# Routing and scattering tokens inside the low-rank attention layer instead of after it

**Profiler page.** One profiled execution on the slowest core, in us unless ns is written; L12 is line 12 of the kernel. 1 busy time (PEld: TensorE's weight loads), 2 busy tenths in 40 slices (PEclk: granted clock), 3 DMA queues, 4 the chain that ended last, 5 costly groups with the idle time before them and its releaser, 6 DMA issues. The chain is left out here.

```text
span 4491.7 us, 84327 instructions
## 1 busy us (share of the span) xinstructions
PE 3291.8 (73%) x23624; PEld 1988.5 (44%) x23624; DVE 3271.1 (73%) x12675; ACT 2302.0 (51%) x4265; POOL 1518.8 (34%) x1262
## 2 busy tenths in 40 slices
PE   4777778998999699998999688766776666311168
PEld 1222224443677444444667455444554444211055
DVE  6999985665788565565888577699999999533254
ACT  5999993333566344443666455555555555100020
POOL 5777761000100122223444422221122112566550
PEclk9999999999999899998999899855555556555575
DMA  2000005000000000000000000000000000200026
GB/s 66 4 4 4 4 4 225 0 0 5 7 7 6 23 0 1 0 0 8 13 13 13 7 0 0 7 4 3 4 4 3 3 4 3 95 21 1 8 86 191
DMA packets 110380, 95.86 MB, mean 21 GB/s; under 512 B 64780, under 2 KB 95704, under 8 KB 107005
## 3 DMA queue, kind: packets, MB, share of 16 engines
q1 hardware_dynamic: 86654, 78.97, 6.1%
q0 software_dynamic: 14336, 10.87, 0.8%
q10 hardware_dynamic: 9216, 4.20, 0.3%
HBM read 55.57 MB, written 57.97 MB: 25 GB/s over the span
## 5 line engine op out<-in xcount | busy, mean ns | idle before, releaser
L394 PE MATMUL PS<-IDENT,a_T 128*77 128x128 f32 (+1 forms) x3584 | 616.5, 311 | 130.3 <-ACT a_Pr L524 109.1
L986 ACT ACTIVATE l_H<-l_H 128x2048 f32<-128x2048 f32 (+2 forms) x256 | 598.2, 2727 | 2.9 <-POOL l_H L1038 2.7
L394 PEld LDWEIGHTS PS<-IDENT,a_T 128*77 128x77 f32 (+1 forms) x3584 | 485.8, 171 | 224.1 <-ACT a_Pr L524 114.8
L1038 POOL TENSOR_TENSOR l_H<-l_feat,l_text 128x4096 f32<-128x4096 f32 x64 | 450.5, 7040 | 131.1 <-PE PS L942 130.5
L942 PE MATMUL PS<-l_H,l_wide 128*32 128x512 f32 (+1 forms) x2560 | 331.7, 594 | 163.2 <-ACT l_H L986 163.2
L1060 DVE TENSOR_TENSOR l_H<-PS,l_text 128x2048 f32<-128x2048 f32 (+1 forms) x192 | 411.9, 2147 | 2.1 <-ACT l_text L1013 2.1
L526 ACT ACTIVATE a_Pr<-PS 77x512 f32<-77x512 f32 (+1 forms) x640 | 375.4, 587 | 55.4 <-PE PS L394 53.1
L608 POOL TENSOR_TENSOR a_T<-a_mx,a_T 128x616 f32<-128x616 f32 x128 | 155.6, 1216 | 726.9 <-DVE a_mx L666 726.9
L409 PE MATMUL PS<-a_Pr,a_vaug 77*32 77x128 f32 (+1 forms) x7168 | 307.1, 318 | 12.5 <-issue 8.3
L1980 POOL DMA_INDIRECT expert_rows<-e3r_row,e3r_rows_at x256 | 253.0, 988 | 138.2 <-issue 89.8
L339 PE MATMUL PS<-a_kblk,a_qT 32*128 32x308 f32 (+1 forms) x2048 | 242.2, 548 | 12.5 <-ACT a_kblk L538 5.4
(11 more groups left out here) (292 smaller groups left out, 8299.2 us busy)
## 6 DMA issues: line engine op xcount, KB each, us to landing
expert_shares<-e_zero SPq DMA_DIRECT2D x16, 1024.0 KB, 22.0
e3c_four<-expert_shares SPq DMA_DIRECT2D x64, 256.0 KB, 3.2
e3x_xin<-expert_rows SPq DMA_DIRECT2D x32, 200.0 KB
expert_rows<-e_zero SPq DMA_DIRECT2D x6, 1024.0 KB, 8.7
a_cT<-in_ctxT SPq DMA_DIRECT2D x128, 38.5 KB, 1.7
X<-in_x SPq DMA_DIRECT2D x8, 512.0 KB, 7.2
e_w<-in_L_ffn_w SPq DMA_DIRECT2D x1, 4096.0 KB, 13.5
expert_rows<-e3r_row,e3r_rows_at POOLq DMA_INDIRECT x256
```

Of the source, the lines that this page charges most:

```text
L394: last = pe.transpose(PS[0:keys, 4 + g % 2, j * S:(j + 1) * S], T[:, u, c:c + keys], m.IDENT[:, :])
L986: act.activation(cells, cells, ACT.Tanh).then_inc(q[f"tanh{part}"], 1)
L1038: pool.tensor_tensor(H[:, a, lo * S:hi * S].rearrange("p (t f) -> p t f", f=S), bcast(feat[:, a, :], 1, hi - lo), bcast(text[:, a, lo:hi], ...
```

**Starting point.**

| what | value |
|---|---|
| time, median of 3 runs (lowest to highest) | 4488.58 us (4487.06 to 4490.65) |
| profiled execution | 4493.48 us, span 4491.7 us |
| VectorE busy over the span | 3271.1 us (73%) |
| GpSimd busy over the span | 1518.8 us (34%) |
| indirect transfers issued in the routing stage | 256, busy 253.0 us |
| GpSimd distances in the low-rank layer, 2 a step | 1216 ns each |

**Computes.**

```python
x = x + _L3_xattn_ref(_layernorm(x), ctx, ctx, ...)   # 16 heads, top 64 of 77 keys
x = x + _L3_ffn_ref(_layernorm(x), router_w, w1, w2)
...
def _L3_ffn_ref(hidden_states, router_w, w1, w2):
    x = hidden_states.reshape(-1, h)
    logits = x @ router_w
    probs_all = jax.nn.softmax(logits, axis=-1)
    top_p, top_i = jax.lax.top_k(probs_all, K)
    ...
    flat = routing_map.T.reshape(-1)
    order = jnp.argsort((~flat).astype(jnp.int32), stable=True)[:P]
    ...
    pos = jnp.arange(P) - starts[expert_id]
    perm_x = x[token_idx]
    buf = jnp.zeros((E, CAP, h), dtype=x.dtype).at[expert_id, pos].set(perm_x)
    h1 = jnp.einsum('ech,ehf->ecf', buf, w1)
    g = jax.nn.silu(h1[..., :I]) * h1[..., I:]
    y = jnp.einsum('eci,eih->ech', g, w2)
    ...
```

**Modification.** The low-rank layer takes a router along. Each group of four finished batches is routed during the steps that follow, as extra work in every engine's step: normalisation on ScalarE from statistics that GpSimd combines for four batches at a time, transposes and logits on TensorE into unused columns of the score banks, maxima and selections on VectorE, and the elementwise arithmetic on GpSimd, where VectorE did it before. GpSimd issues four of the indirect transfers a step. All loops of the layer are written out, and run 14 steps on after the last batch for the router. The separate routing stage with its two blocks is gone, and the expert weights are loaded in eight parts during steps 8 to 36 instead of in one piece in the routing stage.

```diff
+def run_written_out(eng, step, lead, tail, n=B, slots=2):
+    for s in range(-lead, n + tail):
+        step(s, s % slots, s // 2)
...
+    run = run_slots if router is None else run_written_out
+    beyond = 0 if router is None else router.last + 1 - B
...
+                if router is not None:
+                    if real(s):
+                        pe.wait_ge(q["copied0"], q.nth("copied0", s))
+                        pe.wait_ge(q["copied1"], q.nth("copied1", s))
+                    router.tensor(pe, s)
+            run(pe, step, 1, max(lag + 2, beyond), slots=slots)
...
+                if router is not None:
+                    last.then_inc(router.q["stat"], 1)
...
+    r.last = 4 * (NG + 3) + 1
...
+    def columns_read(pe, s):
+        c, v = s // 4, s % 4
+        if v == 1 and have(c - 2):
+            pe.wait_ge(q["yT"], c - 1)
+        if v == 1 and have(c - 3):
+            pe.wait_ge(q["posc"], c - 2)
+        if v == 2 and have(c - 2):
+            pe.wait_ge(q["nl"], c - 1)
+        if v == 3 and have(c - 3):
+            pe.wait_ge(q["wfT"], c - 2)
...
+    def tensor(pe, s):
+        c, v = s // 4, s % 4
+        columns_read(pe, s - 1)
+        if v == 1 and have(c - 2):
+            turn(pe, c - 2)
+        if v == 1 and have(c - 3):
+            positions(pe, c - 3)
+        if v == 2 and have(c - 2):
+            logits(pe, c - 2)
+        if v == 3 and have(c - 3):
+            turn_far(pe, c - 3)
...
+    def scalar_end(act, s):
+        c, v = s // 4, s % 4
+        if v == 0 and have(c - 2):
+            normalise(act, c - 2)
+        if v == 1 and have(c - 2):
+            act.wait_ge(q["yTps"], c - 1)
+        if v == 1 and have(c - 3):
+            act.wait_ge(q["pos"], c - 2)
+        if v == 1 and have(c - 2):
+            copy_yT(act, c - 2)
+        if v == 1 and have(c - 3):
+            copy_positions(act, c - 3)
+        if v == 2 and have(c - 2):
+            negative_logits(act, c - 2)
+        if v == 3 and have(c - 3):
+            copy_far(act, c - 3)
...
+    def deviations(pool, i):
+        st = m.STATS[:, G * i:G * i + G, :]
+        pool.wait_ge(q["stat"], G * i + G)
+        if i >= 1:
+            pool.wait_ge(q["y"], i)
+        pool.tensor_tensor(part[:, 1, :], st[:, :, 1], st[:, :, 4], ALU.subtract).then_inc(q["dif"], 1)
...
+        pool.tensor_tensor(part[:, 5, :], part[:, 4, :], m.MINUS_HALF[:, 0:G], ALU.pow).then_inc(q["rstd"], 1)
...
+    def probabilities(pool, i):
+        prob = rows_of(i)[:, :, D:D + E]
+        pool.wait_ge(q["rec"], i + 1)
+        pool.tensor_tensor(prob, prob, bcast(rec[:, :], 2, E), ALU.mult).then_inc(q["prob"], 1)
+    def chosen(pool, i):
+        u = i % 2
+        pool.wait_ge(q["marked"], i + 1)
+        if i >= 1:
+            pool.wait_ge(q["pos"], i)
+        pool.tensor_scalar(by_expert(mask[:, u, :]), mark[:, :].rearrange("p (g e) -> p g e", e=E + PAD)[:, :, 0:E], -1.5,
+                           None, ALU.is_lt).then_inc(q["mask"], 1)
+        pool.wait_ge(q["mask"], i + 1)
+        for g in range(G):
+            if g or i:
+                pool.wait_ge(q["ahead"], G * i + g)
+            out = ahead[:, u, g + 1, :] if g < G - 1 else ahead[:, (u + 1) % 2, 0, :]
+            pool.tensor_tensor(out, ahead[:, u, g, :], mask[:, u, g * E:(g + 1) * E], ALU.add).then_inc(q["ahead"], 1)
+    def place(pool, i):
+        u = i % 2
+        pool.wait_ge(q["posc"], i + 1)
+        pool.tensor_scalar(near[:, :], posc[:, :], CAP - 1.0, None, ALU.min).then_inc(q["near"], 1)
+        pool.tensor_scalar(over[:, :], posc[:, :], float(CAP), float(SLOTS), ALU.is_ge, ALU.mult).then_inc(q["over"], 1)
+        pool.wait_ge(q["near"], i + 1)
+        pool.tensor_tensor(by_expert(key[:, :]), by_expert(near[:, :]), bcast(slot0[:, :], 1, G), ALU.add) \
+            .then_inc(q["key"], 1)
+        pool.wait_ge(q["over"], i + 1)
+        pool.tensor_tensor(far[:, :], over[:, :], mask[:, u, :], ALU.mult).then_inc(q["far"], 1)
+        pool.wait_ge(q["key"], i + 1)
+        pool.tensor_tensor(near[:, :], key[:, :], mask[:, u, :], ALU.mult).then_inc(q["kept"], 1)
+        if i >= 1:
+            pool.wait_ge(q["skeytop"], i)
+        pool.wait_ge(q["far"], i + 1)
+        pool.wait_ge(q["kept"], i + 1)
+        pool.tensor_tensor(skey[:, :], near[:, :], far[:, :], ALU.add).then_inc(q["skey"], 1)
+        if i >= 1:
+            pool.wait_ge(q["wfTps"], i)
+        pool.tensor_tensor(by_expert(wf[:, :]), by_expert(far[:, :]), rows_of(i)[:, :, D:D + E], ALU.mult) \
+            .then_inc(q["wf"], 1)
...
+    def scatter(pool, i, g):
+        pool.wait_ge(q["at"], i + 1)
+        if i == 0 and g == 0:
+            pool.wait_ge(m.s_cleared, m.cleared)
+        for k in range(K):
+            pool.indirect_dma_start(
+                out=m.rows[:, :],
+                out_offset=bass.IndirectOffsetOnAxis(ap=rows_at[:, i % 3, g * K + k:g * K + k + 1], axis=0),
+                in_=rows_of(i)[:, g, :], in_offset=None,
+                bounds_check=SLOTS - 1, oob_is_err=False).then_inc(q[f"scat{i % 3}"], 16)
+    def pool_first(pool, s):
+        c, v = s // 4, s % 4
+        if v == 0 and have(c - 3):
+            probabilities(pool, c - 3)
+        if v == 0 and have(c - 2):
+            deviations(pool, c - 2)
+            pads(pool, c - 2)
+        if v == 2 and have(c - 3):
+            place(pool, c - 3)
+    def pool_end(pool, s):
+        c, v = s // 4, s % 4
+        if v == 0 and have(c - 3):
+            chosen(pool, c - 3)
+        if v == 2 and have(c - 3):
+            fill_rows(pool, c - 3)
+        if v < 2 and have(c - 4):
+            scatter(pool, c - 4, v + 2)
+        if v >= 2 and have(c - 3):
+            scatter(pool, c - 3, v - 2)
...
+    def minima(dve, i):
+        dve.wait_ge(q["nl"], i + 1)
+        if i >= 1:
+            dve.wait_ge(q["exp"], i)
+        dve.tensor_reduce(mn[:, :], by_expert(nl[:, :]), AX, ALU.min).then_inc(q["mn"], 1)
+    def sums(dve, i):
+        dve.wait_ge(q["exp"], i + 1)
+        dve.tensor_reduce(lsum[:, :], rows_of(i)[:, :, D:D + E], AX, ALU.add).then_inc(q["lsum"], 1)
+    def reciprocals(dve, i):
+        dve.wait_ge(q["lsum"], i + 1)
+        if i >= 1:
+            dve.wait_ge(q["prob"], i)
+        dve.reciprocal(rec[:, :], lsum[:, :]).then_inc(q["rec"], 1)
+    def best(dve, i):
+        dve.wait_ge(q["prob"], i + 1)
+        dve.sem_inc(q["passed"], 1)
+        for g in range(G):
+            last = dve.max(top[:, 8 * g:8 * g + 8], rows_of(i)[:, g, D:D + E])
+        last.then_inc(q["top"], 1)
+    def best_four(dve, i):
+        dve.wait_ge(q["top"], i + 1)
+        dve.memset(top[:, :].rearrange("p (g e) -> p g e", e=8)[:, :, K:8], -1.0).then_inc(q["topk"], 1)
+    def marks(dve, i):
+        dve.wait_ge(q["topk"], i + 1)
+        dve.wait_ge(q["padded"], i + 1)
+        if i >= 1:
+            dve.wait_ge(q["mask"], i)
+        dve.sem_inc(q["passed"], 1)
+        for g in range(G):
+            last = dve.match_replace(mark[:, g * (E + PAD):(g + 1) * (E + PAD)], top[:, 8 * g:8 * g + 8],
+                                     rows_of(i)[:, g, D:ROW], -2.0)
+        last.then_inc(q["marked"], 1)
...
+    def vector_first(dve, s):
+        c, v = s // 4, s % 4
+        if v == 3 and have(c - 2):
+            minima(dve, c - 2)
+    def vector_third(dve, s):
+        c, v = s // 4, s % 4
+        if v == 3 and have(c - 2):
+            sums(dve, c - 2)
+        if v == 0 and have(c - 3):
+            best(dve, c - 3)
+        if v == 2 and have(c - 3):
+            keys_in_order(dve, c - 3)
+    def vector_fourth(dve, s):
+        c, v = s // 4, s % 4
+        if v == 0 and have(c - 3):
+            best_four(dve, c - 3)
+    def vector_last(dve, s):
+        c, v = s // 4, s % 4
+        if v == 3 and have(c - 2):
+            reciprocals(dve, c - 2)
+        if v == 0 and have(c - 3):
+            marks(dve, c - 3)
...
-            with nc.Block() as block:
...
-                @block.gpsimd
-                def _(pool):
-                    norm_gpsimd(pool, m)
-                @block.vector
-                def _(dve):
-                    dve.memset(ones[:, :], 1.0)
-                    dve.memset(ahead[:, :, :], 0.0)
-                    norm_vector(dve, m)
-                    dve.wait_ge(m.s_weights, m.weight_loads)
-                    dve.tensor_copy(before[:, :], before_f[:, :])
-            with nc.Block() as block:
-                @block.sync
-                def _(sp):
-                    sp.dma_start(w1[:, :, :], t[n + "w1"]).then_inc(q["loaded"], 16)
-                    sp.dma_start(w2[:, :, :], t[n + "w2"]).then_inc(q["loaded"], 16)
-                    sp.wait_ge(q["loaded"], 32)
...
-                    norm_gpsimd_rest(pool, m)
-                    pool.wait_ge(m.s_cleared, m.cleared)
-                    def step(s, v, c):
-                        u = v % 2
-                        pool.wait_ge(q["at"], q.nth("at", s))
-                        pool.sem_inc(q["held"], 1)
```

(100 more changed lines are left out.)

334 lines of the change are left out of this document (161 added, 173 removed).

**Forecast.** The prediction took VectorE, busy 285 of 300 us, to bound the low-rank layer and indirect transfers to pace the routing stage. Its terms summed as 4488 - 410 + 65 - 30 + 80 = 4193 us; it predicted 4195, range 4155 to 4255.

**After the run.** Faster: a run takes 6.5% less time than it did.

| what | before | after |
|---|---|---|
| time, median of 4 runs (lowest to highest) | 4488.63 us (4487.06 to 4490.65) | 4197.72 us (4196.42 to 4199.51) |
| ratio, 95% interval | | 0.9352 (0.9336 to 0.9368) |
| span of the profiled execution | 4491.7 us | 4194.7 us |
| low-rank layer, first VectorE memset to last statistics | 951.7 us | 971.6 us |
| from there to the first instruction of the experts' block | 408.8 us | 94.8 us |

The change takes 291 us off, against a forecast of 4195 us in a range of 4155 to 4255. In the two profiled spans the difference is 297 us. The three stretches account for it, one longer by 19.9 us and two shorter by 314.0 and 3.4, with a start of the layer that is 0.5 us later.

A forecast was written before the change was run, and what follows sets the result against it.

The forecast's parts named there:

- The routing stage: Between low-rank layer and experts' block: about 410 us, paced by indirect transfers at 1.28 us each, removed as a separate stretch.
- VectorE's router work: In the low-rank layer: about 3.5 us a group, 55 us in all on VectorE, plus perhaps 10 of waits.
- Written-out loops: In the low-rank layer: give back the jumps, 25.5 us ahead of the first MAX8, about 30 over the layer.
- The tail: After the last batch: some 40 transfers, 50 us, plus about 30 for the last two groups and block's end: 80 us.
- GpSimd was said to hold: In the low-rank layer: GpSimd's transfers, distances, biases and router arithmetic take 44 of about 57 us for four steps.
- only through the distances: In the low-rank layer: GpSimd's lateness reaches VectorE only by the distances, which have slack until the next step.
- The strongest way to the other side: In the low-rank layer: GpSimd stretches, pacing steps at 21 us instead of 14; layer grows some 430, time about 4590 us.

**Why the prediction was right.**

The main cause of the 291 us is that 208 of the 256 indirect transfers, which GpSimd issues one each 1.28 us, now run beneath a layer that another engine bounds. With all of them held back to the end and everything else of the change in place, the kernel took 4477.4 us, 280 more than the changed kernel's 4197.7. Everything else of the change, the written-out loops included, gains 13 us by itself. With the transfers left out of the kernel before, its routing stage went from 408.8 to 158.0 us: they, and not the arithmetic or its chain of waits, made up 251 us of what was removed. The forecast was 4195 us. Term by term:

- The routing stage was said to be about 410 us, paced by the transfers. It was 408.8 us, and without its transfers 158.0. The pacing is most of it but not all: 256 transfers at 1.28 us are 328 us.
- VectorE's router work was said to cost the layer 65 us, 55 of work (16 groups at 3.5) and 10 of waits. With the loops alone written out the layer took 921.8 us, in the changed kernel 971.6, so it cost 50. The work was the mis-sized part: VectorE's busy time rose from 886.4 to 923.5 us, by 37. Only 14 of the 16 groups have that work inside the layer, at about 2.65 us each. The waits were nearly right, 13 us, but they do not lie where the layer ran full: from 3000 to 3850 us VectorE's waits in the router's instructions came to 0.2 us, while the last three steps took 24.9 us in place of 13.9.
- Written-out loops were said to give back about 30 us. With that edit alone the layer was 30.0 us shorter and the kernel took 4462.4 us against 4490.6. Before, VectorE showed 25.5 us of issue time in 13 waits ahead of the first MAX8, about one for each turn of the loop in that window; written out, that wait is gone. The Trainium skill, Runtime: NRT & Kernel Launch, section Instruction fetch mechanics, says that a taken branch to instructions outside the two pages that an engine holds makes it fetch them before it goes on, and gives this as one reason why kernels prefer unrolling; these 13 waits and their end agree with it.
- The tail was said to be 80 us: 40 transfers, 50 us, and 30 of other work. It was 94.8 us. The step that failed here is the count: 48 transfers were still to be issued, that is the whole of the last three groups, or 61 us at 1.28; the rest, 33 us, was nearly right. GpSimd worked out the slots of the third group from the end from 3863.1 us on, 8 us before the last batch was done, and since slots, keys and transfers of a group follow one another in order there, none of its 16 transfers had gone out.
- GpSimd was said to hold, with 44 of about 57 us in four steps. In the changed kernel it is busy 195.6 of 300 us, and with the 0.30 us behind each transfer that is about 43 of the 58.6 us that four steps take. Its lateness was said to reach VectorE only through the distances, which GpSimd takes in each step. That path stayed quiet, but there was a second one: with one more GpSimd addition behind each transfer VectorE waited 34.4 us for the router's sort keys, which GpSimd makes, and in the changed kernel it waited 3.5 us for them in the last steps. The 208 transfers cost the layer 6.0 us in all: without them it took 965.6 us.
- The layer came out 15 us shorter than forecast and the tail 15 us longer; the two errors cancelled, which is luck, and why the sum is better than its terms.

The strongest way to the other side that the prediction named was that transfers and arithmetic on GpSimd would stretch beside a busy VectorE until GpSimd paced the steps. A transfer did not stretch: 994 ns against 991. The Trainium skill, SBUF — State Buffer, section SBUF: two separate sides, warns that VectorE in a two-port mode locks GpSimd out of writing the descriptors of its transfers; with this layer's mix of VectorE instructions no such lockout shows in the 994 ns. But the danger on that side was nearer than the forecast's argument made it. With the transfers doubled the layer grew by 191.7 us and the kernel took 4450.6, while GpSimd was still idle for 212 us waiting on VectorE. GpSimd arithmetic of the same time in place of the second transfers cost the layer 40.7 us only, and second transfers with 8% of the bytes cost it 173.4: it is the number of transfers that slows the layer, not their bytes and not GpSimd's capacity. In the trace of the kernel with doubled transfers VectorE waits for issue 0.6 us beside the first four of each run of eight and 105 us beside the other four, so the changed kernel, with four in a run, stays on the near side. Why VectorE waits there stays open.

**What to carry to other kernels.**

A stage that is paced by the issuing of transfers on one engine can be folded under a stage that another engine bounds; count what the bounding engine gains in work (here 50 us, 37 of VectorE's work and 13 of its waits) and what is left behind the last item (here three groups of 16 transfers and their chain, 95 us), and the rest is the gain. Price the tail by the in-order queue of the issuing engine, group by group, not by the share of work done so far. Before adding more transfers beneath such a stage, run them doubled once: spare time on the issuing engine does not say whether the others bear it. More runs of four with a pause between them look safer than longer runs, by the trace; that was not tried.

**What the runs showed of the hardware that was not expected.**

- Twice as many row transfers in the layer, runs of eight in a step in place of four, made VectorE wait 100 us for issue by 3850 us, in 173 waits of up to 1.2 us, in the middle of rows of equal instructions. Four steps went from 58.7 to some 73.5 us. Nearly all of the waits come from the fifth transfer of a run on. With second transfers of 8% of the bytes it was 86 us in 151 waits, with GpSimd arithmetic in their place 0.6 us. At four in a step it was 2.1 us. The waits stay when the doubled transfers move few bytes: 39.5 us beside 133 transfers of 0.68 MB in all, and 0.8 us beside the changed kernel's 80 transfers of 4.03 MB.
- In a run of 256 transfers without a pause the distance between starts was 1.28 us for some 280 us and then 1.40.
- An elementwise pass over 128x256 numbers with two immediate operations took GpSimd 1087 ns and one with two tensors 638 to 727 ns; in the routing stage of before VectorE did passes of that shape in 413 to 440 ns.
